# Expert layers with weights spread by transfers and blocks written out; scores ahead of the next projection in masked attention

**Profile.** One profiled execution on the slowest core, in us unless ns is written; L12 is line 12 of the kernel. 1 busy time (PEld: TensorE's weight loads), 2 busy tenths in 40 slices (PEclk: granted clock), 3 DMA queues, 4 the chain that ended last, 5 costly groups with the idle time before them and its releaser, 6 DMA issues. The chain is left out here.

```text
span 2083.8 us, 29579 instructions
## 1 busy us (share of the span) xinstructions
PE 1811.3 (87%) x9880; PEld 1443.0 (69%) x9932; DVE 1178.3 (57%) x2370; ACT 817.1 (39%) x1684; POOL 471.5 (23%) x344
## 2 busy tenths in 40 slices
PE   3369998999997999997788764999989999779998
PEld 3257766999995777775444442888778888657776
DVE  4644446888883444444655336555457777454444
ACT  1213336777761333331343412222145565323332
POOL 0012216554531222122100024354300000012221
PEclk7559998999996999998866666999989999869999
DMA  2011112000001111111000010000030000101110
GB/s 76 0 34 46 45 47 91 2 1 2 2 2 43 46 45 45 45 38 48 2 5 3 4 51 0 31 31 15 1 122 1 2 1 1 40 15 46 45 45 35
DMA packets 19228, 60.14 MB, mean 29 GB/s; under 512 B 3888, under 2 KB 4784, under 8 KB 18224
## 3 DMA queue, kind: packets, MB, share of 16 engines
q1 hardware_dynamic: 18400, 57.55, 8.5%
q10 hardware_dynamic: 720, 1.18, 0.1%
HBM read 57.42 MB, written 1.31 MB: 28 GB/s over the span
## 5 line engine op out<-in xcount | busy, mean ns | idle before, releaser
L504 POOL TENSOR_TENSOR f_w_lo<-f_raw,f_w_hi 128x768 fp32r<-128x768 f32 x74 | 136.2, 1841 | 568.5 <-ACT f_w_hi L468 568.5
L78 PE MATMUL psum<-h_hi,f_w_hi 128*128 128x512 f32 x592 | 239.5, 405 | 0.0
L80 PE MATMUL psum<-h_lo,f_w_hi 128*128 128x512 f32 x592 | 236.2, 399 | 0.0
L79 PE MATMUL psum<-h_hi,f_w_lo 128*128 128x512 f32 x592 | 236.2, 399 | 0.0
L491 ACT ACTIVATE f_a_hi<-f_act 128x512 fp32r<-128x512 f32 x148 | 93.7, 633 | 359.9 <-DVE f_act L541 341.3
L537 DVE TENSOR_TENSOR f_gated<-f_silu,psum 128x512 f32<-128x512 f32 x148 | 101.8, 688 | 234.0 <-PE psum L80 234.0
L544 DVE TENSOR_TENSOR f_a_lo<-f_act,f_a_hi 128x512 fp32r<-128x512 f32 x148 | 102.5, 692 | 103.5 <-ACT f_a_hi L491 103.5
L78 PE MATMUL psum<-f_a_hi,f_w_hi 128*128 128x512 f32 x296 | 143.9, 486 | 4.3 <-DVE f_a_lo L544 4.3
L79 PEld LDWEIGHTS psum<-h_hi,f_w_lo 128*128 128x128 f32 x592 | 113.3, 191 | 27.8
L78 PEld LDWEIGHTS psum<-h_hi,f_w_hi 128*128 128x128 f32 x592 | 113.5, 192 | 27.2 <-issue 1.1
L80 PEld LDWEIGHTS psum<-h_lo,f_w_hi 128*128 128x128 f32 x592 | 113.1, 191 | 27.7
(11 more groups left out here) (371 smaller groups left out, 4823.8 us busy)
## 6 DMA issues: line engine op xcount, KB each, us to landing
f_raw<-in_f_w SPq DMA_DIRECT2D x74, 384.0 KB, 3.0
x_raw<-in_x_w SPq DMA_DIRECT2D x8, 768.0 KB, 4.3
l_raw<-in_l_w SPq DMA_DIRECT2D x7, 768.0 KB, 4.3
x_raw<-in_x_w SPq DMA_DIRECT2D x8, 640.0 KB, 3.9
r_w<-in_r_w SPq DMA_DIRECT2D x1, 1152.0 KB, 7.2
x<-in_x SPq DMA_DIRECT2D x1, 1024.0 KB, 6.1
q_w<-in_fside SPq DMA_DIRECT2D x1, 1024.0 KB, 4.8
x_wk<-in_x_wk SPq DMA_DIRECT2D x1, 1024.0 KB, 4.9
```

The source lines that it names most:

```text
L78: pe.matmul(out, w_hi, v_hi, start=first, stop=False)
L79: pe.matmul(out, w_lo, v_hi, start=False, stop=False)
L80: return pe.matmul(out, w_hi, v_lo, start=False, stop=last)
L504: pool.tensor_tensor(w_lo[s][:, :], raw[s][:, :], f32(w_hi[s][:, :]), ALU.subtract)\
```

**Starting point.**

- median of 3 runs: 2078.18 us (2073.28 to 2084.59)
- profiled execution, its own time: 2085.78 us
- span in the profile: 2083.8 us
- mean granted TensorE clock: 0.891 of full speed
- PE (matmul) busy: 1811.3 us, 87%
- PEld (weight load) busy: 1443.0 us, 69%
- DVE (VectorE) busy: 1178.3 us, 57%
- ACT (ScalarE) busy: 817.1 us, 39%
- POOL (GpSimd) busy: 471.5 us, 23%

**Computes.**

```python
x = x + tanh(g_xattn[0]) * _L0_xattn_ref(_layernorm(x), ...)   # quantized products
x = x + tanh(g_ffn[0])   * _L0_ffn_ref(_layernorm(x), ...)     # 16 experts of 128, 4 chosen, 128 shared
x = x + tanh(g_xattn[1]) * _L1_xattn_ref(_layernorm(x), ...)
x = x + tanh(g_ffn[1])   * _L1_ffn_ref(_layernorm(x), ...)     # 8 experts of 512, 2 chosen
x = x + tanh(g_xattn[2]) * _L2_xattn_ref(_layernorm(x), ...)
x = x + tanh(g_ffn[2])   * _L2_ffn_ref(_layernorm(x), ...)
x = x + tanh(g_xattn[3]) * _L3_xattn_ref(_layernorm(x), ...)   # masked attention, 16 heads, 4 sequences
x = x + tanh(g_ffn[3])   * _L3_ffn_ref(_layernorm(x), ...)     # 16 experts of 176, 4 chosen, 352 shared
# an expert layer, L0:
scores = sigmoid(h @ router_w.T)
topk_w = scores of the 4 largest of scores + router_bias, over their sum
comb   = zeros((T, E)).at[arange(T)[:, None], topk_idx].set(topk_w)
a      = silu(einsum('th,efh->tef', h, gate_w)) * einsum('th,efh->tef', h, up_w)
routed = einsum('tef,te,ehf->th', a, comb, down_w)
shared = (silu(h @ shared_gate.T) * (h @ shared_up.T)) @ shared_down.T
```

**Patch.** In the expert layers the shared experts' rows come first among the blocks (by order of the weights on the host), and rows of shared experts are not weighted at all. The combination weights are no longer taken to a block's rows by a matmul per unit. They are transposed once in float32, copied to SBUF, stored to DRAM, and each fill of 128 rows by 1024 tokens is spread over the partitions by transfers into one of three buffers; consecutive blocks with the same owners share a fill. Where the first fill is one expert's, it is made by a product with a row of ones. The selecting tables, their loads and the split into three bf16 parts are gone. The first unit's gate and up products precede the router's. The loops over pairs of blocks are written out. On ScalarE the squares of the norm no longer follow the wait for the small loads. In attention without normed queries and keys, the scores of step j are issued before the projection of j+2.

```diff
+def row_owners(widths, shared, blocks):
+
+
+    experts = len(widths)
+    of_row = [experts] * shared + [e for e in range(experts) for _ in range(widths[e])]
+    of_row += [experts - 1] * (blocks * P - len(of_row))
+    out = []
+    for b in range(blocks):
+        runs = []
+        for r in range(P):
+            e = of_row[b * P + r]
+            if runs and runs[-1][0] == e:
+                runs[-1] = (e, runs[-1][1], r + 1)
+            else:
+                runs.append((e, r, r + 1))
+        out.append(runs)
+    return out
...
+    owners = row_owners(widths, shared, blocks)
+    fill_of, fills = [], []
+    for b in range(blocks):
+        if all(e == experts for e, _, _ in owners[b]):
+            fill_of.append(None)
+        else:
+            if not fills or fills[-1] != owners[b]:
+                fills.append(owners[b])
+            fill_of.append(len(fills) - 1)
+    by_product = fills[0] == [(0, 0, P)]
+    filled_first = 1 if by_product else 0
+    units = 2 * blocks
+    weighted = [fill_of[j // 2] is not None for j in range(units)]
+    done_at = 2 if shared else 1
...
-    sel = k.sb(f"{tag}_sel", [P, blocks * P], BF16)
+    comb_rows = k.sb(f"{tag}_comb_rows", [P, TOK], F32)
+    spread = [k.sb(f"{tag}_spread{s}", [P, TOK], F32) for s in range(3)]
+
+    stored_rows = nc.dram_tensor(f"{tag}_stored_rows", (rows, TOK), F32, kind="Internal").ap()
...
+            def spread_rows(fill):
+                if fill == filled_first:
+                    sp.wait_ge(rows_ready, 1)
+                    sp.dma_start(stored_rows, comb_rows[0:rows, :]).then_inc(rows_stored, 16)
+                    sp.wait_ge(rows_stored, 16)
+                if fill >= 3:
+                    sp.wait_ge(act_ready, weighted_to(last_unit(fill - 3)))
+                for e, r0, r1 in fills[fill]:
+                    sp.dma_start(spread[fill % 3][r0:r1, :], stored_rows[e, :].partition_broadcast(r1 - r0))\
+                        .then_inc(spread_loaded[fill % 3], 16)
+
+            load(0)
+            sp.dma_start(rw[:, :, :], router).then_inc(rw_loaded, 16)
             if bias is not None:
-                sp.dma_start(f.bias[:, :], bias.partition_broadcast(P)).then_inc(small_loaded, 16)
-            sp.dma_start(raw[1][:, :], weights[1, :, :]).then_inc(raw_loaded[1], 16)
-
-            def load(b, s):
-
+                sp.dma_start(f.bias[:, :], bias.partition_broadcast(P)).then_inc(bias_loaded, 16)
+            load(1)
+            filled = filled_first
+            for b in range(2, blocks):
                 sp.wait_ge(w_hi_ready, b - 1)
                 sp.wait_ge(w_lo_ready, b - 1)
-                sp.dma_start(raw[s][:, :], weights[bass.ds(b, 1), :, :].rearrange("b p n -> p (b n)"))\
-                    .then_inc(raw_loaded[s], 16)
-
-            with sp.Fori(1, loop_to) as pair:
-                load(pair * 2, 0)
-                load(pair * 2 + 1, 1)
-            for b in range(2 * loop_to, blocks):
-                load(b, b % 2)
+                load(b)
+                if fill_of[b] is not None and filled <= fill_of[b]:
+                    spread_rows(filled)
+                    filled += 1
...
-                    if first:
-                        for t in range(TILES):
-                            if t == 0:
-                                pe.wait_ge(sem["parts_ready"], 1)
-                            last = pe.transpose(turned[:, t * P:(t + 1) * P], parts[:, t, :], k.ident_bf[:, :])
-                        last.then_inc(sem["turned"], 1)
-                        pe.wait_ge(sem["comb_t_ready"], 1)
-                    else:
-                        pe.wait_ge(act_ready, j)
-
-                    sel_b = sel[:, bass.ds(b * P, P)]
-                    pe.matmul(cb_ps[:, :], sel_b, comb_t[:, cols], start=True, stop=True).then_inc(cb_ready, 1)
-                    if not first:
...
+            def turn_weights():
+                pe.wait_ge(f.comb_ready, 1)
+                for t in range(TILES):
+                    last = pe.transpose(wide_ps[0:rows, t * P:(t + 1) * P], f.comb[:, t, :], k.ident[:, :])
+                last.then_inc(turned, 1)
+                if by_product:
+                    pe.wait_ge(rows_ready, 1)
+                    for half in range(2):
+                        cols = slice(half * HALF, (half + 1) * HALF)
+                        last = pe.matmul(wide_ps[:, cols], k.one[0:1, :].to_broadcast([1, P]), comb_rows[0:1, cols],
+                                         start=True, stop=True)
+                    last.then_inc(product_made, 1)
+
+            pe.wait_ge(k.h_hi_ready, 2)
+            pe.wait_ge(k.h_lo_ready, 2)
+            for j in range(units):
+                project(j)
+                if j == 0:
+                    route()
+                if j == done_at:
+                    turn_weights()
+                if j >= 1:
+                    add_y(j - 1)
+            add_y(units - 1)
...
+            def copy_rows():
+                act.wait_ge(turned, 1)
+                act.activation(comb_rows[0:rows, :], wide_ps[0:rows, :], ACT.Copy).then_inc(rows_ready, 1)
+                if by_product:
+                    act.wait_ge(product_made, 1)
+                    act.activation(spread[0][:, :], wide_ps, ACT.Copy).then_inc(product_copied, 1)
+
+            split(0)
+            norm_scalar_squares(act, k)
+            act.wait_ge(rw_loaded, 16)
+            act.activation(rw_hi[:, :, :], rw[:, :, :], ACT.Copy).then_inc(router_hi, 1)
+            norm_scalar_parts(act, k)
+            split(1)
+            for j in range(units):
+                gate_of(j)
+                if j == 0:
+                    if not weighted[0]:
+                        high(0)
+                    score()
+                else:
+                    if j == done_at:
+                        copy_rows()
+                        if weighted[0]:
+                            high(0)
+                    high(j)
+                if j % 2 == 0 and 1 <= j // 2 < blocks - 1:
+                    split(j // 2 + 1)
...
+            def weigh(j):
+                fill, cols = fill_of[j // 2], slice(j % 2 * HALF, (j % 2 + 1) * HALF)
+                dve.wait_ge(gated_ready, j + 1)
+                if fill == 0 and by_product:
+                    dve.wait_ge(product_copied, 1)
+                else:
+                    dve.wait_ge(spread_loaded[fill % 3], 16 * loads_to(fill))
+                dve.tensor_tensor(act32[j % 2][:, :], gated[j % 2][:, :], spread[fill % 3][:, cols], ALU.mult)\
+                    .then_inc(act_ready, 1)
...
-            three_parts(dve, chain, parts, f.comb[:, :, :], rest[:, :, :], rows).then_inc(sem["parts_ready"], 1)
+            for j in range(units):
+                gate_up(j)
+                if j == 0:
+                    if not weighted[0]:
+                        low(0)
+                    if bias is not None:
+                        dve.wait_ge(bias_loaded, 16)
+                    if shared:
+                        chain.done(dve.memset(f.comb[:, :, experts:experts + 1], 1.0))
+                    route_vector(dve, chain, k, f)
+                else:
+                    if j == 1 and weighted[0]:
+                        weigh(0)
+                        low(0)
+                    if weighted[j]:
+                        weigh(j)
+                    low(j)
...
                 prepare_vo(2)
             for j in range(HEAD_STEPS + 5):
                 u, p = j // 2 + AHEAD, late_pair(j)
+                if not normed and j < HEAD_STEPS:
+                    scores(j)
                 if j + 2 < HEAD_STEPS:
                     project(j + 2)
-                if j < HEAD_STEPS:
+                if normed and j < HEAD_STEPS:
                     scores(j)
                 if normed and j % 2 == 0 and u < units:
                     key_unit(u)
```

More of the change, by code:

```diff
@@ L282, in route_vector, with ffn_phase @@
     chain.done(dve.reciprocal(f.total[:, :], f.total[:, :]))
[L283 to L293, removed]
+    dve.tensor_tensor(f.comb[:, :, 0:n], f.chosen[:, :, :], f.total[:, :].unsqueeze(2).to_broadcast([P, TILES, n]),
+                      ALU.mult).then_inc(f.comb_ready, 1)
 class Ffn:
     pass
-def ffn_phase(k, tag, kind, experts, shared, blocks, gate, weights, router, select, bias):
+def row_owners(widths, shared, blocks):
[13 more added lines that the diff above has]
+    return out
+def ffn_phase(k, tag, kind, widths, shared, blocks, gate, weights, router, bias):
     nc = k.nc
     f = Ffn()
+    experts = len(widths)
     f.kind, f.experts = kind, experts
@@ L309, in ffn_phase, with weighted_to, last_unit @@
     rows = experts + (1 if shared else 0)
+    owners = row_owners(widths, shared, blocks)
[12 more added lines that the diff above has]
+    done_at = 2 if shared else 1
+    def weighted_to(j):
+        return sum(weighted[:j + 1])
+    def last_unit(fill):
+        return max(j for j in range(units) if fill_of[j // 2] == fill)
```

(201 more changed lines are left out.)

41 lines of the change are left out of this document (17 added, 24 removed).

**Outcome.** The edit saved 3.6% of the run time.

| | before | after |
|---|---|---|
| median | 2081.08 us (4 runs) | 2008.42 us (4 runs, 1992.42 to 2012.28) |
| ratio after / before | | 0.9641, 95% interval 0.9581 to 0.9702 |
| span in the profile | 2083.8 us | 2007.2 us |
| mean granted TensorE clock | 0.891 | 0.895 |

What follows compares the result with a forecast made beforehand. The prediction took TensorE, busy 87% of the span, to bound the kernel where the change acts. Its terms, 34 + 32 = 66 us with the starts at zero, led from 2078 to 2012 us, range 1994 to 2044.

Steps and rivals of the forecast that it cites:

- the removed selecting products: Expert layers in steady state: each of 148 units loses one product's slot of 0.23 us on TensorE, 34 us less.
- the order in masked attention: Masked attention: scores put 0.7 us earlier release two TensorE waits, 0.5 us by 64 heads, 32 us less.
- the starts of the expert layers: Starts of the three expert phases: shared wait and earlier squares against new serial steps, together zero, give or take 8 us.
- Its strongest way to the other side: Expert layers: written-out blocks wait for instructions or late fills, 1.2 us by 74 blocks, 89 us, time 2101 us.

**Why the prediction was right, and which of its terms were off.**

The prediction was 2012 us, as the sum of 34 us from the removed selecting products, 32 us from the order in masked attention and nothing from the starts of the expert layers. The kernel took 2008.42 us, 0.9641 of before (0.9581 to 0.9702). The main causes of the 73 us are the two that it named, the order in masked attention with 36 us and the removed selecting products with about 31; a third one, which it had put at zero, gave another 13 us, and 4 us were lost in a phase that nothing touched. What the terms missed adds up to some 10 us: 13 more from the starts, 4 more from masked attention, 3 less from the selecting products, 4 lost in the untouched phase. The medians moved 4 us less than the two profiles, and the base was 3 us higher than the forecast's (2081.08 against 2078.18 us); so it is in part luck that the time lies within 4 us of the forecast.

- **Masked attention, 36 us of the 76.6 between the two profiled spans (predicted 32).** TensorE waited at two seams of a step for low parts that VectorE made only after the scores' minimum. With the scores issued ahead of the projection the step fell from 3.94 to 3.29 us and the phase from 291.3 to 255.3 us; with the order alone put back in the changed kernel the phase took 291.4 us. That the wait lies in VectorE's queue was shown from its side too: with TensorE's order as before, but the low part that the mixing product waits for made ahead of the minimum, the seam ahead of the mixing closed (0.43 to 0.12 us) and the phase took 271.3 us (the kernel 2061.72); the seam ahead of the projection stayed open (0.36 us), and that it hangs on VectorE is read from the end of the low part, 0.15 us ahead of it. The term was sized 0.5 us per step, from the two gaps of 0.31 and 0.19 us, times 64 heads. A step in the middle of the phase gave 0.65, because at both seams the first matmul after the wait was followed by the next one after 0.20 us instead of 0.12: 0.31 + 0.19 + 2 x 0.08 = 0.66. But not all 64 steps gave it: the last five and some of the first shrank by 0.3 us or less, and over the phase it is 36 / 64 = 0.56. So the term came near by two errors against each other, too little per step and too many steps; that the wait is VectorE's and that the earlier scores end it was right.

- **Selecting products, about 31 us (predicted 34).** TensorE's queue in the expert layers had no gap, so a matmul less is its slot less: a unit fell from 4.41 to 4.19 us in all three layers, 0.21 to 0.22 us and so a little under the slot of 0.23 that the forecast multiplied. Behind the fifth unit's output this made 27.5 us, and 15 units at 0.22 us in front of it make 3.3 more, which is worked out and not seen alone. With a matmul on zeros put back in that place, the unit took 4.41 us again and the layers 27.4 us more. The written-out loops have no part in it: written out alone in the kernel before, they gave 1.0006 (0.9976 to 1.0036). The slot of 0.23 us is that of the other 512-column matmuls around it at a granted clock of 1.00; at 0.50 they follow one another after 0.43 us (663.03 to 663.46 us, second layer after). The Trainium skill, "TensorE: Matmul & The Clock Gate", section "Wait — 56ns, not 53.3ns?", gives 215.7 ns from start to start at 2.4 GHz and 426.7 ns at 1.2 GHz, and the trace agrees within 0.02 us.

- **Starts of the expert layers, 13 us (predicted 0, give or take 8).** This is the term that was mis-sized. Up to the fifth unit's output the three layers gained 6.8, lost 3.1 and gained 12.6 us; without the 3.3 us of the selecting products 13 us remain. The prediction saw that the squares of the norm would no longer stand behind the table's load, but gave it no number. In the trace of before, ScalarE waited for that load with the squares queued behind it (3.42 us in the second layer), and the whole norm and then TensorE hung on them. With the squares moved ahead of that wait in the kernel before (and GpSimd's reciprocal root ahead of the router's low part), tables still loaded, the layers of one profile took 17.3 us less, and the kernel 13.2 us less by the medians, 0.9949 (0.9929 to 0.9968), which is 7 to 15 us. In that profile the gain is more than the wait, and TensorE's clock makes part of it: the 32 short matmuls that sum the squares ran at a granted clock of 0.50 in the second layer before (6.98 us, after 4.66 us of waiting) and of 1.00 with the squares ahead (3.73 us, after 0.96 us); over the three layers these matmuls make 8.2 of the 17.3 us.

  The other parts are known less well. Moving the first unit ahead of the router is worth 7.5 us in sum (a single profile with it put back), and 17.3 + 7.5 - 13 leaves some 12 us that the weights' new way costs in series; that is a difference only, of numbers from single profiles. In the second layer, where no shared rows fill it, transposes, copies, the product with ones and the weighting behind them take 7.5 us up to the first output product. That this layer's start grew by 3.1 us is within what the same code does: in three profiles whose code is the same up to there, its first output product came 46.9, 48.3 and 42.6 us after the phase's start, and the 32 short matmuls took 5.56, 6.99 and 3.73 us at granted clocks of 0.64, 0.50 and 1.00, though the squares were early in all three. So the clock's part of the gain is not there every time. Up to that product the three layers together took 120.4, 122.1 and 118.8 us, so the sum of 13 us is firmer than its parts.

- **Its strongest way to the other side**, written-out blocks that wait for instructions or late fills (2101 us), did not come: behind the starts the units are even at 4.19 us, and VectorE waited 0.6 us in all for fills by transfer. Its price of 1.2 us per block was worked out from no row. The Trainium skill, "Runtime: NRT & Kernel Launch", section "Instruction fetch mechanics", says that instructions are fetched ahead in sequence and that a taken branch to a page that isn't held costs a stall, so that written-out code is to be preferred; these loops showed no such stall in either form.

- **What is left.** The attention with rotated positions, whose code is the same, took 4.2 us more in the profile of after. It spread from 247.7 to 264.3 us over the profiles, so this is no effect of the change that could be told apart.

**What to carry to other kernels.**

A matmul in a gapless queue is worth close to its distance to the next start, times its count: here 0.21 to 0.22 us a unit for a slot of 0.23. Where TensorE waits briefly in every step, look up which engine's queue holds the part it waits for and what stands ahead of it there: starting that engine's blocking input earlier, or moving the part forward, closed the gaps here, and with each gap the slower first matmul after it went too. Then count the steps that really wait, and not all of them. Instructions queued behind a wait for a load that they don't need are to be priced like any other term, together with the clock at which TensorE works after its wait; and where an untouched phase swings by several us, compare phase by phase and not whole times.

**What the runs showed that was not expected.**

The same code of the attention with rotated positions took from 247.7 to 264.3 us. The windows view of that phase alone, in the kernel after and in the one with the matmul put back (busy us and counts of PE, PEld, DVE, ACT and POOL, then the granted clock):

```profile
932.24:1196.51 264.27, 208.18 (x1312) 119.73 (x1313) 137.77 (x161) 96.61 (x118) 21.71 (x17) 0.71 0.04 12
```

```profile
950.91:1198.60 247.69, 189.28 (x1312) 111.24 (x1313) 137.41 (x161) 96.59 (x118) 21.72 (x17) 0.79 0.04 13
```

VectorE, ScalarE and GpSimd are busy equally long; TensorE is granted 0.71 and 0.79 of its clock on the mean, between its levels of 1.2 and 2.4 GHz, and busy 18.9 us longer at the lower one. In this phase it works in short stretches between waits (busy share 76 to 79%). Runs of one kernel lie up to 20 us apart (1992.42 to 2012.28 after), about what this phase alone swings by; whether it makes all of it was not tried.
